# A masked-attention graph layer on one core: finer first tiles, one joint root on Pool, two conversions to ScalarE, and another product order for the last two loads

## What was changed

Quads 0 and 1 are made tile by tile (before, quad 0 alone); the statistics of quad 2 stand between the low parts of quad 0, and masks 1 and 2 stand among the low parts on VectorE. One Pool instruction of five columns takes the roots of quad 0's variances and of the bound; ScalarE's squared sum carries the factor F/4 as its scale. Pool's scales of quad 1 no longer stand behind the logits of quad 2. Mask 2 goes from ScalarE to VectorE and mask 4 from VectorE to ScalarE; masks 49 and 50 go to ScalarE, and the finish of the last plain pair moves one load later on VectorE. The last two loads take the products in the order M5, M3, M1, M6, M7, M2, M4, with a finish of its own for the last pair. Statistics of quad 2 are split per tile by helpers `sums_of` and `mean_and_variance`, and `finish_last` is shown in part; renamed buffers and semaphores are left out below.

```diff
+FINE_QUADS = 2
...
+LAST_ORDER = (3, 0, 4, 1, 2, 5, 6)
...
-        return QUAD + quad
+        return QUAD * quad + QUAD if quad < FINE_QUADS else QUAD * FINE_QUADS + quad - FINE_QUADS + 1
...
     def by_act(n):
         if n < TALL:
-            return n % 3 != 1
+            return n % 3 != 1 and n != 2 or n == 4
         if n < FIRST_FAST:
             return n % 2 == 1
-        return (n - FIRST_FAST) % GROUPS in ACT_GROUPS
+        return (n - FIRST_FAST) % GROUPS in ACT_GROUPS or n in (FIRST_FAST + 1, FIRST_FAST + 2)
...
                 pool.tensor_tensor(neg_mean[:, half, :], mean_var[:, half, :, 0], minus_one[:, :], ALU.mult)\
                     .then_inc(neg_mean_ready, 1)
-                pool.tensor_scalar(var_eps[:, half, :], mean_var[:, half, :, 1], EPS, 4.0, ALU.add, ALU.mult)\
-                    .then_inc(var_eps_ready, 1)
+                bases = first_bases[:, 1:1 + QUAD] if quad == 0 else var_eps[:, half, :]
+                pool.tensor_scalar(bases, mean_var[:, half, :, 1], EPS, 4.0, ALU.add, ALU.mult).then_inc(var_eps_ready, 1)
                 pool.wait_ge(var_eps_ready, quad + 1)
-                pool.tensor_tensor(rstd[:, own], var_eps[:, half, :], neg_half_power[:, :], ALU.pow).then_inc(rstd_ready, 1)
+                if quad == 0:
+                    pool.wait_ge(r_squared_ready, 1)
+                    pool.tensor_tensor(bound_rstd[:, 0:1 + QUAD], first_bases[:, :], powers[:, :], ALU.pow).then_inc(rstd_ready, 1)
+                else:
+                    pool.tensor_tensor(rstd[:, own], bases, neg_half_power, ALU.pow).then_inc(rstd_ready, 1)
+            def shifts(quad):
+                half = quad % 2
+                own = slice(quad * QUAD, quad * QUAD + QUAD)
                 pool.wait_ge(neg_mean_ready, quad + 1)
                 pool.wait_ge(rstd_ready, quad + 1)
                 pool.tensor_tensor(shift[:, own], neg_mean[:, half, :], rstd[:, own], ALU.mult).then_inc(shift_ready, 1)
             def exponent_bias():
-                pool.wait_ge(norm2_ready, 1)
-                pool.tensor_scalar(r_squared[:, :], norm2[:, :], F / 4.0, None, ALU.mult).then_inc(r_squared_ready, 1)
-                pool.wait_ge(r_squared_ready, 1)
-                pool.tensor_tensor(bound[:, :], r_squared[:, :], half_power[:, :], ALU.pow).then_inc(bound_ready, 1)
-                pool.wait_ge(bound_ready, 1)
-                pool.tensor_scalar(exp_bias[:, :], bound[:, :], -1.0, LOG_SCALE, ALU.mult, ALU.add).then_inc(exp_bias_ready, 1)
+                pool.wait_ge(rstd_ready, 1)
+                pool.tensor_scalar(exp_bias[:, :], bound, -1.0, LOG_SCALE, ALU.mult, ALU.add).then_inc(exp_bias_ready, 1)
...
             logits(0)
+            shifts(0)
             scales(0)
             for quad in range(1, QUADS):
                 normalisers(quad)
+                shifts(quad)
                 logits(quad)
-                if quad >= 2:
+                if quad == 1:
+                    scales(1)
+                if quad >= 3:
                     scales(quad - 1)
...
+            def low_tile(at):
+                dve.wait_ge(g_hi_ready, at + 1)
+                dve.tensor_tensor(g[:, 1, at, 0:C], g_quad[:, at // QUAD % 2, at % QUAD, 0:C], g[:, 0, at, 0:C], ALU.subtract)\
+                   .then_inc(g_ready, 1)
             def low_parts(quad):
-                half = quad % 2
-                if quad == 0:
-                    for t in range(QUAD):
-                        dve.wait_ge(g_hi_ready, t + 1)
-                        dve.tensor_tensor(g[:, 1, t, 0:C], g_quad[:, half, t, 0:C], g[:, 0, t, 0:C], ALU.subtract)\
-                           .then_inc(g_ready, 1)
-                else:
-                    own = slice(quad * QUAD, quad * QUAD + QUAD)
-                    dve.wait_ge(g_hi_ready, g_count(quad))
-                    dve.tensor_tensor(g[:, 1, own, 0:C], g_quad[:, half, :, 0:C], g[:, 0, own, 0:C], ALU.subtract)\
-                       .then_inc(g_ready, 1)
+                own = slice(quad * QUAD, quad * QUAD + QUAD)
+                dve.wait_ge(g_hi_ready, g_count(quad))
...
+                dve.wait_ge(evacuated, base + 3)
+                dve.tensor_tensor(m(M_1), m(M_1), m(M_5), ALU.subtract).then_inc(closed, 1)
+                dve.wait_ge(evacuated, base + 5)
+                dve.tensor_tensor(den_parts[:, :, :], ms[:, M_3:M_6, :, HALF], ms[:, M_5:M_1:M_6 - M_5, :, HALF], ALU.add)\
+                   .then_inc(closed, 1)
+                done(2)
+                dve.tensor_tensor(m(M_5), m(M_1), m(M_7), ALU.subtract).then_inc(closed, 1)
...
+                dve.tensor_tensor(m(M_6), m(M_2), m(M_6), ALU.add).then_inc(closed, 1)
+                dve.wait_ge(evacuated, base + 7)
+                dve.tensor_tensor(m(M_4), m(M_5), m(M_4), ALU.subtract).then_inc(closed, 1)
+                done(14)
+                add_rows(1, M_7, 2, 0, closed)
...
             statistics(1)
             logit_parts(1)
-            for quad in range(QUADS):
-                if 1 <= quad < QUADS - 2:
+            for t in range(QUAD):
+                low_tile(t)
+                sums_of(2, t)
+            make_mask(1)
+            mean_and_variance(2)
+            low_tile(4)
+            low_tile(5)
+            make_mask(2)
+            low_tile(6)
+            low_tile(7)
+            logit_parts(2)
+            statistics(3)
+            logit_parts(3)
+            for quad in range(2, QUADS):
+                if quad < QUADS - 2:
                     statistics(quad + 2)
                     logit_parts(quad + 2)
                 low_parts(quad)
...
                         make_mask(n)
                 if quad in EARLY_QUADS:
                     sum_quad(quad)
-                if quad == 0:
-                    statistics(2)
-                    logit_parts(2)
...
+                if n == FIRST_FAST + 1:
+                    finish_plain(PLAIN_PAIRS - 1)
                 if n >= FIRST_FAST:
...
-                if group == 0 and TALL_PAIRS < pair <= PLAIN_PAIRS:
+                if group == 0 and TALL_PAIRS < pair < PLAIN_PAIRS:
                     finish_plain(pair - 1)
                 if pair > PLAIN_PAIRS and group in (1, 2, 3):
                     finish_pair(pair - 1, group - 1)
-            finish_pair(PAIRS - 1, 0)
+            finish_last(PAIRS - 1)
             count_far()
-            for piece in (1, 2, 3):
-                finish_pair(PAIRS - 1, piece)
             raise_flag()
         @block.scalar
...
             def weight_sums():
                 act.wait_ge(a2_ready, 1)
-                nc.scalar.activation(h_rows[:, 1, 0, :], a2, ACT.Square, accum_out=norm2[:, 0:1])\
-                    .then_inc(norm2_ready, 1)
+                nc.scalar.activation(h_rows[:, 1, 0, :], a2, ACT.Square, scale=(F / 4.0) ** 0.5, accum_out=r_squared)\
...
                 if quad - 2 in EARLY_QUADS:
...
                     at = quad * QUAD + t
                     nc.scalar.activation(g_quad[:, half, t, 0:F], x_tile(at), ACT.Relu, bias=g_shift[:, at:at + 1],
                                          scale=g_scale[:, at:at + 1]).then_inc(g_made, 1)
-                    if quad == 0:
+                    if quad < FINE_QUADS:
+                        act.wait_ge(e_column_ready, quad + 1)
                         act.wait_ge(g_made, at + 1)
                         nc.scalar.activation(g[:, 0, at, 0:C], g_quad[:, half, t, 0:C], ACT.Copy).then_inc(g_hi_ready, 1)
-                if quad > 0:
+                if quad >= FINE_QUADS:
+                    act.wait_ge(e_column_ready, quad + 1)
                     act.wait_ge(g_made, quad * QUAD + QUAD)
                     nc.scalar.activation(g[:, 0, own, 0:C], g_quad[:, half, :, 0:C], ACT.Copy).then_inc(g_hi_ready, 1)
...
-                for i, (which, _, _) in enumerate(PRODUCTS):
-                    if i < COUNT - 1:
-                        act.wait_ge(acc_done, TALL_DONE + (COUNT - 1) * index + i + 1)
+                for place, i in enumerate(LAST_ORDER if pair == PAIRS - 1 else range(COUNT)):
+                    which = PRODUCTS[i][0]
...
             act.wait_ge(table_loaded, 1)
             weight_sums()
-            for n in (0, 2):
-                assert by_act(n)
             make_mask(0)
             exponents(0)
             for quad in range(QUADS):
-                if 1 <= quad < QUADS - 1:
+                if FINE_QUADS <= quad < QUADS - 1:
                     exponents(quad + 1)
                 make_quad(quad)
                 if quad == 0:
...
                 for n in (2 * quad, 2 * quad + 1):
                     if n > 0 and by_act(n):
                         make_mask(n)
+                if quad == 1:
+                    exponents(2)
             for pair in range(TALL_PAIRS):
                 make_h_rows(pair)
...
                 n = pair
                 wait_converted(pe, n)
-                if pair >= 2:
+                if pair >= 2 * FINE_QUADS:
                     pe.wait_ge(g_ready, g_count(pair // 2))
```

(113 more changed lines are left out.)

24 lines of the change are left out of this document (11 added, 13 removed).

## What the kernel has to compute

```python
h = jnp.maximum(_layernorm(x, axis=-1), 0.0)          # x: 8192 x 256 f32
s1 = h @ W1.T + b1;  u = s1 @ Ww[0] + bw[0]
v = (h @ W2.T) @ Ww[0]
att = jnp.where(adj > 0, u[:, None] + v[None, :], NEG_BIG)   # adj: 8192 x 8192 int32
att = softmax(att, axis=1)
prop = att @ h
has = (jnp.sum(adj, axis=1) > 0)[:, None]
prop = has * prop + (1 - has) * h
out = x + 0.5 * prop + 0.5 * h
```

## Baseline

| what | value |
|---|---|
| median of three runs | 859.76 us (856.95 to 860.75) |
| the profiled execution's own time | 856.27 us |
| its span, first to last instruction | 854.7 us |
| mean granted TensorE clock | 0.993 |
| busy: PE, DVE, ACT, POOL | 826.0, 636.6, 450.4, 74.3 us |
| moved by DMA | 294.93 MB, mean 345 GB/s |
| chain that ended last | PE 83%, DVE 5%, ACT 4%, POOL 3%, issue 3% |

### One profiled run, no edit

One profiled execution on the slowest core, in us unless ns is written; L12 is line 12 of the kernel. 1 busy time (PEld: TensorE's weight loads), 2 busy tenths in 40 slices (PEclk: granted clock), 3 DMA queues, 4 the chain that ended last, 5 costly groups with the idle time before them and its releaser, 6 DMA issues.

```text
span 854.7 us, 18480 instructions
## 1 busy us (share of the span) xinstructions
PE 826.0 (97%) x7384; PEld 717.1 (84%) x7384; DVE 636.6 (74%) x1689; ACT 450.4 (53%) x550; POOL 74.3 (9%) x171
## 2 busy tenths in 40 slices
PE   6799999998999999999999999999999999999996
PEld 4588788887888888888888888888888888888885
DVE  5898975888767778777776777767687876777875
ACT  3787888884445454444444453444445444545442
POOL 3576740000000000000000000000000000000000
PEclk9899999999999999999999999999999999999998
DMA  8688989987999999999999999998999999999991
GB/s 337 247 323 341 360 335 354 378 307 276 388 360 362 363 361 351 371 361 375 369 357 355 345 360 363 372 365 332 365 354 357 388 370 366 354 367 342 360 354 56
DMA packets 50950, 294.93 MB, mean 345 GB/s; under 512 B 5552, under 2 KB 5936, under 8 KB 18096
## 3 DMA queue, kind: packets, MB, share of 16 engines
q1 hardware_dynamic: 50320, 292.71, 90.7%
q10 hardware_dynamic: 544, 1.05, 0.4%
HBM read 285.34 MB, written 8.39 MB: 344 GB/s over the span
## 4 chain that ended last, share of the span: by engine, by line
PE 83%; DVE 5%; ACT 4%; POOL 3%; issue 3%; DMA 1%; SPq 0%; DVEq 0%; POOLq 0%; ACTq 0%
PE ps L905 74%; PE ps L872 7%; ACT stage L732 2%; PE ps L853 2%; DVE mask L439 1%; POOL mean_part L363 1%; DVE stats L403 1%; POOL rstd L346 1%; ACT mask L776 1%; ACT g L739 1%; DMA adj_sb<-in_adj_tiled 1%; DMA w_a<-in_w 0%; DVE rows L467 0%; DVE mean_var L406 0%; DVE g L431 0%
## 5 line engine op out<-in xcount | busy, mean ns | idle before, releaser
L905 PE MATMUL ps<-t_all,mask 128*128 128x258 f16 (+1 forms) x4160 | 528.5, 273 | 2.2 <-DVE mask L439 2.2
L905 PEld LDWEIGHTS ps<-t_all,mask 128*128 128x128 fp8e4 x4160 | 401.4, 97 | 62.2 <-DVE mask L439 2.7
L776 ACT ACTIVATE mask<-adj_sb 128x2048 uint8<-128x2048 int32 x133 | 253.4, 1908 | 267.9 <-DMA adj_sb<-in_adj_tiled 237.8
L905 PE MATMUL ps<-g,mask 128*128 128x258 f16 (+1 forms) x1664 | 250.7, 272 | 0.0
L450 DVE TENSOR_TENSOR mask<-mask 128x512 uint16<-128x512 uint16 x208 | 88.2, 424 | 133.8 <-ACT mask L776 129.5
L905 PEld LDWEIGHTS ps<-g,mask 128*128 128x128 fp8e4 x1664 | 160.6, 96 | 23.2
L439 DVE TENSOR_SCALAR mask<-adj_sb 128x2048 uint8<-128x2048 int32 x123 | 150.4, 1223 | 27.3 <-DMA adj_sb<-in_adj_tiled 25.5
L853 PE MATMUL ps<-g,mask 128*128 128x257 f16 x1024 | 117.0, 276 | 12.9 <-ACT mask L776 6.6
L853 PEld LDWEIGHTS ps<-g,mask 128*128 128x128 fp8e4 x1024 | 99.7, 98 | 30.3 <-ACT mask L776 7.4
L792 ACT ACTIVATE stage<-ps 128x258 f32<-128x258 f32 (+1 forms) x182 | 70.1, 385 | 90.7 <-PE ps L905 83.7
L453 DVE TENSOR_TENSOR mask<-mask 128x256 uint16<-128x256 uint16 x208 | 60.7, 292 | 7.1
(11 more groups left out here) (86 smaller groups left out, 330.4 us busy)
## 6 DMA issues: line engine op xcount, KB each, us to landing
adj_sb<-in_adj_tiled SPq DMA_DIRECT2D x256, 1024.0 KB, 7.2
rows<-in_x SPq DMA_DIRECT2D x32, 256.0 KB, 7.9
out<-rows SPq DMA_DIRECT2D x31, 256.0 KB, 3.8
t_all<-in_x SPq DMA_DIRECT2D x14, 512.0 KB, 4.4
t_all<-in_x ACTq DMA_DIRECT2D x2, 512.0 KB, 5.4
out<-rows SPq DMA_DIRECT2D x2, 128.0 KB, 1.7
w_a<-in_w SPq DMA_DIRECT2D x1, 128.0 KB, 4.2
w_col<-in_ww SPq DMA_DIRECT2D x1, 0.5 KB, 2.6
```

The costliest lines, as they stand in the source:

```text
L776: nc.scalar.activation(mask[:, halves_of(n)[0], :], adj_sb[:, slot, :], ACT.Tanh, scale=STEEP).then_inc(act_masks, 1)
L905: done = nc.tensor.matmul(sums, fast_planes(n)[:, plane, c, :], moving, start=pair == 0, stop=pair == PAIRS - 1)
```

## A guess before measuring

The prediction took TensorE to bound the kernel outside a few gaps. Gains of 4 us at the start, 1.5 us at load 48 and about 0.8 us at the end sum to 6.3 us: 859.76 - 6.3 = 853.5 us, range 849.0 to 858.0.

## On the chip

The kernel now needs 0.67% less time.

The changed kernel takes 853.5 us (median of 17 runs, 850.38 to 859.27), the kernel before 860.0 us (17 runs, 856.95 to 863.83): a ratio of 0.9933, 95% interval 0.9914 to 0.9951.

The account below looks back on a forecast made before the run.

Parts of the forecast that it names:

- 4 us at the start: Start of the kernel: net gain counted of the 7.5 us in reach, after a second gap of some 4 us.
- 0.8 us at the end: After the last evacuation starts: about 0.8 us of 4.7 goes, M1 and denominators sooner, net of a wait for block sums.
- TensorE bounds the kernel, so idle TensorE time is what counts: Outside a few gaps: 906 matmuls in 100 us late in the run at full clock; idle TensorE time is won.
- The rival: Before load 32: early gain reappears as adjacency waits, small waits and ScalarE masks cost 3 us more; 861.5 us, no separate chance.
- as long as the adjacency keeps pace: Whole kernel: condition on winning idle TensorE time, with DMA busy 97% beside TensorE late in the run.
- mask 2 on VectorE and quad 1's scales free, mask 2 near 20 to 22 us, first gap gone: Early: mask 2 near 20 to 22 us, loads 4 and 5 issued earlier, the 6.20 us gap before 29.31 gone.
- the joint root starts the first tile 1 to 1.5 us sooner: At the start: the joint root was to start the first tile 1 to 1.5 us sooner.
- a second gap of some 4 us around 29 to 33 us, with a clock drop: Early: work ahead of quad 2's low part and masks 4, 5 on ScalarE open some 4 us; clock may drop again.
- the 7.5 us in reach: Start of the kernel: the total the prediction saw in reach, of which it counted 4 us net.
- two conversions at load 48, 1.5 us: Two conversions moved at load 48 remove most of the 1.90 us gap at 208: 1.5 us.

## Review

### Why the prediction came out right, and where it was off

The prediction said 853.5 us and named three gains: 4 us at the start, 1.5 us where the product loads begin, 0.8 us at the end. Measured were 853.5 us against 860.0 us, ratio 0.9933. In the profiled executions the three are 3.4, 1.6 and 1.1 us. The mechanism was right in its main steps; that the number was hit to the decimal is luck, as the start fell short by 0.6 us, the two later gains were larger by 0.4 us together, and the 17 runs spread over 9 us around the median.

**The main cause is the release of quad 1 from quad 2.** (Load n is MB n of the adjacency, counted from 0, mask n its conversion to 0/1 bytes; quad 0 serves loads 0 and 1, quad 1 loads 2 and 3, and so on.) In the kernel before, ScalarE idled 6.27 us for Pool's logits of quad 2 before it made quad 1 at 24.28 us, and mask 2 stood behind that; TensorE waited 6.20 us. In the changed kernel quad 1 starts at 17.15 us, and this wait is gone. With only Pool's scales of quad 1 put back behind quad 2's normalisers, quad 1 started 4.1 us later, the matmuls of load 4 4.1 us later, and the kernel took 857.08 us, 3.6 us above the changed kernel by the medians; its ratio to the kernel before is 0.9994 (0.9967 to 1.0022), which by itself would make the loss about 5 us. The second half of the release, that ScalarE makes its exponents of quad 2 behind quad 1, was never put back, and the release was not run without quad 1 made tile by tile; what each is worth is open. The rest of the gain is late: the whole changed start alone gave 0.9968 (0.9944 to 0.9991), and the late parts alone, which are the two conversions at load 48, the later finish of the last plain pair and the other order of the last products, gave 0.9972 (0.9950 to 0.9994).

**Step: TensorE bounds the kernel, so idle TensorE time is what counts.** Right as a reading of the gaps: TensorE's busy time moved by 0.7 us of 826 while the span fell by 6.0. The rival, that the early gain comes back as waits for adjacency before load 32 (861.5 us by the prediction; its own terms, 4 us lost and 3 us added, give 853.5 + 7 = 860.5), did not come: the waits between load 4 and load 32 sum to 3.5 us, where those behind load 2 summed to 4.2 us before. But "as long as the adjacency keeps pace" is a real condition. These are waits between 210 and 840 us of ScalarE's masks, for a load and for TensorE to free a buffer, and of TensorE for a mask (us in total, times, longest): first in the kernel before, then in the changed kernel, then in the kernel with the bound's root apart, which took 862.11 us.

```profile
ACT mask L776 <- DMA adj_sb<-in_adj_tiled: 226.2, 82, 5.8
...
ACT mask L776 <- PE ps L905: 30.2, 20, 3.3
```

```profile
ACT mask L852 <- DMA adj_sb<-in_adj_tiled: 241.8, 88, 5.9
...
ACT mask L852 <- PE ps L982: 21.4, 13, 3.3
```

```profile
ACT mask L851 <- DMA adj_sb<-in_adj_tiled: 307.4, 100, 6.8
...
PE ps L981 <- ACT mask L851: 3.5, 5, 1.7
...
ACT mask L851 <- PE ps L981: 1.7, 1, 1.7
```

ScalarE's wait for TensorE is time by which the loads are ahead: 30.2 us before, 21.4 us in the changed kernel, 1.7 us in the execution of 862.11 us, where TensorE itself waited. From the first product matmul to the last evacuation the changed kernel took 645.9 us; five profiled executions of variants with the same late parts took 645.7 (twice), 646.9, 651.8 and 655.6 us. So adjacency and TensorE are nearly level, and this stage is the likely source of the spread of 850.38 to 859.27 us over the runs; one execution of each kernel does not prove it. Late in the run TensorE is busy all the time, does 905 matmuls in 100 us, and 359 GB/s go with them. The Trainium skill, "DMA: Bandwidth & Descriptors", section "Specifications", puts the memory side of one core near 358 GB/s. The trace does not bear this out as a limit of this kernel: windows of 4 us of the changed kernel show 400 to 433 GB/s, and the late 359 GB/s are for the most part what TensorE's pace asks for (28 matmuls to a load of 1.05 MB, so 905 of them take 34 MB in 100 us).

**Step: mask 2 on VectorE and quad 1's scales free, mask 2 near 20 to 22 us, first gap gone.** The times were right (mask 2 ended at 20.86 us), and loads go on meanwhile: the DMA share is 0.87 over 25 to 30 us, where it was 0.00. The weights of the two parts were left open and are unequal: with mask 2 back on ScalarE and mask 4 back on VectorE the kernel took 853.33 us, load 4 began 0.39 us later, and the wait before load 2 was 0.98 us. Once quad 1 is released, this exchange is nearly worthless; without the release it was not tried.

**Step: the joint root starts the first tile 1 to 1.5 us sooner.** The first tile came 1.20 us sooner (14.06 against 15.26), but the step named the wrong source. With the bound's root as an instruction of its own, the first matmul came at 14.38, 0.32 us later; that much is no more than other variants with the joint root differ among themselves (13.97 to 14.33). On Pool, the logits of quad 0 ended at 12.62 us before, at 11.33 with the roots apart, and at 11.06 in the changed kernel: 0.3 us of 1.6 are the joint root's. The rest is read from the trace, not tried. The shift (0.20 us, from 9.72) and the product for the squared norm (0.24 us, from 10.00) no longer stand ahead of the bound's root, which starts at 9.54 instead of 10.32 us in the kernel with the roots apart; and the last three instructions of the chain took 0.70 us instead of 1.18, for a reason that is open. Not all of Pool's gain reaches TensorE: in the changed kernel ScalarE is still at mask 0 when the logits are ready, and makes the exponents at 11.29 us, right behind it.

**Step: a second gap of some 4 us around 29 to 33 us, with a clock drop.** It was 4.56 us before load 4, matmuls resuming at 33.74. It was to come from the statistics and logit parts of quads 2, 3 and 4 ahead of quad 2's low part on VectorE, and from masks 4 and 5 queued on ScalarE. The trace shows one order behind most of it: ScalarE idled 3.86 us for Pool's logits of quad 3 before it made quad 2 (28.65 us), and mask 4 (31.79 us), which ended the gap, stood behind that. The statistics of quad 4 cost nothing there, as VectorE idled 1.35 us for ScalarE before the low part. Of the 7.5 us in reach, a gap of 4 us leaves 3.5, which is nearer to the 3.4 us measured than the 4 us that the prediction counted.

TensorE's granted clock averaged 0.66 over 30 to 40 us; 384 matmuls took 45.15 us, where 192 at full clock take 21.31, so about 2.5 us went to the clock. The kernel before paid the same: 256 matmuls in 30.89 us, where 128 take 14.27, 2.4 us. So the clock gave nothing back. When quad 2 was freed from quads 3 and 4 in turn, load 4 came 1.7 us sooner and load 6 then waited 1.46 us for quad 3: 855.92 us, ratio 0.9951 (0.9921 to 0.9981), no gain on the changed kernel.

**Step: two conversions at load 48, 1.5 us.** Measured 1.7: the waits before loads 49 and 50 were 0.29 + 1.90 us, now 0.48 us. The step from first product matmul to last evacuation shrank by 1.6 us (647.53 to 645.93).

**Step: 0.8 us at the end.** Measured 1.1: from the start of the last evacuation to the end of the last row 4.75 us before, 3.65 us now.

### What to carry to other kernels

Where a preparation pipeline feeds the bottleneck in order, look for an engine that idles for item n+2 while item n+1 is what the consumer needs; here freeing that order was worth 3.6 to 5 us, and the shifts of work between engines under 0.5 us (masks 2 and 4) and 1.7 us (masks 49 and 50). Freeing the next item in the same way moved the gap one item on, so check which item the consumer waits for next before expecting the same again. When two resources are nearly level, a profile shows only who is ahead in that execution; read the spare time of the other one too. And before a difference of 0.3 us between two traces is given a cause, look how far traces differ that should not.

### What the runs showed of the hardware

In the kernel before, TensorE waited 6.20 us before the matmuls at 29.31 us. Two of its windows, the end of that wait and a later one (range, us, busy us and instructions of PE, PEld, DVE, ACT, POOL, granted clock, DMA share, GB/s):

```profile
28.00:32.00 4.00, 2.69 (x13) 1.92 (x14) 3.93 (x16) 4.00 (x5) 2.07 (x4) 0.50 0.37 97
...
36.00:40.00 4.00, 4.00 (x39) 3.50 (x38) 3.93 (x13) 3.73 (x6) 0.00 (x0) 1.00 0.87 292
```

The Trainium skill, "TensorE: Matmul & The Clock Gate", section "What's actually happening", describes two clock states, 1.2 GHz after idling and 2.4 GHz after activity; the traces agree, with 13 matmuls in 2.69 us at the low level (granted clock 0.50), 4.8 in a microsecond, against 39 in 4 us at the high one, 9.8 in a microsecond.

A low clock came behind shorter waits too. In the kernel with quad 1's scales put back, a wait of 2.23 us before 108.44 us was followed by this:

```profile
106.00:110.00 4.00, 1.77 (x11) 1.13 (x10) 3.96 (x10) 3.49 (x6) 2.43 (x2) 0.83 0.42 131
110.00:114.00 4.00, 4.00 (x29) 3.17 (x28) 3.01 (x11) 3.43 (x4) 3.33 (x8) 0.74 1.00 391
```

Its 320 matmuls from there took 37.07 us, where 192 and 128 at full clock take 21.31 and 14.27: 1.5 us lost. With only the changed start, the clock was 0.58 over 16 to 20 us, behind waits of 1.55 and 0.53 us with two matmuls between them.

Other waits kept the full clock. The changed kernel waited 1.93 us before load 22, the place of the 2.23 us above, and lost nothing; the kernel with the scales put back waited 2.64 us before load 2, at 25.04 us (64 matmuls in 7.22 us); and the kernel with the bound's root apart waited 3.03 us before load 10, at 60.04 us (192 matmuls in 21.32 us, granted clock 1.00). So the length of such a wait alone does not tell: one of 2.2 us was followed by a loss of 1.5 us, one of 3.0 us by none. Nor is the price of a longer wait fixed: behind 4.54 us in that last kernel it was 1.7 us (192 matmuls in 22.98 us), behind 4.56 us in the changed kernel 2.5 us.
